# Self attention: sums, values and maxima turned by VectorE, the maxima's rows by DMA, and the steps in a new order

### Which function is being tuned?

```python
def _L1_attn_ref(X, W_qkv, W_out):
    b, s, _ = X.shape
    h, d = (N_HEADS, D_QKV)            # 16, 64
    scale = d ** 0.5
    qkv = X @ W_qkv
    qkv = qkv.reshape(b, s, h, d, 3)
    q, k, v = (qkv[..., 0], qkv[..., 1], qkv[..., 2])
    scores = jnp.einsum('bqhd,bkhd->bhqk', q, k) / scale
    weights = jax.nn.softmax(scores, axis=-1)
    attn = jnp.einsum('bhqk,bkhd->bqhd', weights, v)
    return attn.reshape(b, s, h * d) @ W_out
...
x = x + _L1_attn_ref(_layernorm(x, axis=-1), L1_attn_W_qkv, L1_attn_W_out)
```

### What does the change do?

The maxima of a chunk are written by VectorE to 8 of 32 columns, transposed by VectorE in blocks of 32, and taken to their two rows of `mrow` (now two buffers) by four DMA transfers; the steps `ma` and `mb` are gone from TensorE, ScalarE and the ring. The sums are transposed by VectorE ahead of the reciprocal, which then takes one column of each block; the values are transposed out of PSUM by VectorE in place of ScalarE's copy, multiplied by the broadcast reciprocal, and transposed back into OT. `av` waits for each tile's exponential and not for all four. The order of steps comes from a table of times, ten units a chunk, with the maxima's products begun 15 units ahead of the chunk, and VectorE has an order of its own, shifted by `LATER`.

```diff
+    LATER = {"max": 0.00, "rows": -0.70, "av": 1.30, "scale": -1.10}
...
+            for k, t in enumerate((0.00, 1.90, 4.00, 6.40)):
+                add(o + t, "exact", c * NT + k, NC * NT)
+            add(o + 8.10, "av", c, NC)
+        for c in range(NC + 3):
+            o = 10.0 * c
+            for i, t in enumerate((-15.00, -11.30, -9.70, -8.10)):
+                at_chunk(c, o + t, "max", c * NT + i, NC * NT)
+            at_chunk(c, o - 5.70, "rows", c, NC)
+            at_chunk(c, o - 19.60, "half", c, NC)
+            at_chunk(c, o - 17.60, "q", c, NC)
+            at_chunk(c, o - 17.60, "k", c, NC)
+            at_chunk(c, o + 21.60, "scale", c, NC) if c < NC - 2 else None
+            if c < NC - 1:
+                at_chunk(c, o + (14.50 if c in (3, 4) else 14.60), "sum", c, NC)
+        at_chunk(0, 27.00, "stat", 1, 1)
+        at_chunk(0, 38.70, "htok", 1, 1)
+        for n in range(KC):
+            add(56.30 + 0.1 * n, "norm", KC + n, KC)
+        for c in range(NC):
+            turns = ((c, 5.90), (c, 10.00)) if c >= 6 else ((c, 4.70),) if c not in (4, 5) else ()
+            for m, (_, t) in enumerate(turns):
+                n = NT + c if c < NT else HALF * NT + 2 * (c - 6) + m
+                add(10.0 * c + t, "va", n, HALF * NT)
+                add(10.0 * c + t, "vb", n, HALF * NT)
+        end = 10.0 * NC
+        add(end, "scale", NC - 2, NC)
+        add(end - 0.10, "sum", NC - 1, NC)
+        add(end + 6.30, "scale", NC - 1, NC)
         for i in range(NT):
-            add("out", i, NT)
-        return steps
-
-    BANKED = ("q", "k", "va", "vb", "norm", "ma", "mb", "sum", "av", "out")
-    FULL = ("q", "k", "va", "vb", "norm", "ma", "mb", "sum", "out")
+            add(end + 5.30 + 0.1 * i, "out", i, NT)
+        return [st for _, _, st in sorted(found)], [st for _, _, st in sorted((t + LATER.get(st[0], 0.0), n, st) for t, n, st in found)]
...
+        nmax, nmax_T = s.sb("nmax", [P, 32], F32R), s.sb("nmax_T", [P, 32], F32R)
...
-                elif kind == "ma":
-                    halves = [free_bank(pe, b, order, (which, n, rel)) for which in ("ma", "mb")]
-                    reach(pe, maxed, "max", b, order, ("max", n * NT + NT - 1, rel))
-                    for i in range(NT):
-                        m_up, m_low = (pe.matmul(dst[:, i * D:(i + 1) * D], nmax[rows, i, :], ident_r[rows, rows], start=True, stop=True,
-                                                 skip_group_check=True) for dst, rows in zip(halves, (UPPER, LOWER)))
-                    m_up.then_inc(ring_full.sem, 1)
-                    m_low.then_inc(ring_full.sem, 1)
...
-                        reach(pe, drained["act"], "act", b, order, ("mb", c, rel))
+                        rows_in(pe, b, order, c, rel)
...
-                    exped.wait(pe, b, NT * (n + 1))
                     dst = free_bank(pe, b, order, st)
                     if n in (0, NC // 2):
                         v = n // (NC // 2)
                         reach(pe, drained["dve"], "dve", b, order, ("vb", v * NT + NT - 1, rel))
                     for k in range(NT):
+                        exped.wait(pe, b, NT * n + k + 1)
...
-                elif kind in ("ma", "mb"):
-                    of_half = mrow[:, :].rearrange("p (i h x) -> p h i x", h=2, x=D)[:, int(kind == "mb"), :, :]
-                    act.copy(of_half, src[:, 0:NT * D].rearrange("p (i x) -> p i x", x=D)).then_inc(drained["act"].sem, 1)
...
-                elif kind == "av":
-                    valued.wait(act, b, n + 1)
-                    scaled.wait(act, b, n - 1)
-                    act.copy(Oraw[:, n % 2, :], bank_of(order, st)).then_inc(lifted.sem, 1)
...
-            for st in order.steps:
+            for st in order.vector_order:
...
+                    if i == 0:
+                        turned_max.wait(dve, b, n_rows)
+                    dve.tensor_reduce(nmax[:, i:2 * NT:NT], SM[:, :, :], AX.X, ALU.max, negate=True).then_inc(maxed.sem, 1)
+                elif kind == "rows":
+                    maxed.wait(dve, b, n_max)
+                    rowed.wait(dve, b, MROWS * n_rows)
+                    n_rows += 1
+                    dve.transpose(nmax_T[:, :].bitcast(F32), nmax[:, :].bitcast(F32)).then_inc(turned_max.sem, 1)
...
-                    dve.reciprocal(rcp[:, :], bank_of(order, st)).then_inc(done, 1)
+                    dve.transpose(turned[:, :, :].rearrange("p c x -> p (c x)"), bank_of(order, st)).then_inc(done, 1)
+                    reach(dve, drained["dve"], "dve", b, order, st)
+                    dve.reciprocal(rcp[:, :], turned[:, :, 0]).then_inc(inverted.sem, 1)
+                elif kind == "av":
+                    valued.wait(dve, b, n + 1)
+                    weighed.wait(dve, b, n - 1)
+                    dve.transpose(turned_av[:, n % 2, :, :].rearrange("p c x -> p (c x)"), bank_of(order, st)).then_inc(lifted.sem, 1)
                 elif kind == "scale":
-                    reach(dve, drained["dve"], "dve", b, order, ("sum", n, rel))
+                    inverted.wait(dve, b, n + 1)
                     lifted.wait(dve, b, n + 1)
-                    dve.tensor_tensor(OT[:, n, :], Oraw[:, n % 2, :], rcp[:, :], ALU.mult).then_inc(scaled.sem, 1)
+                    scaled.wait(dve, b, n)
+                    dve.tensor_tensor(turned[:, :, :], turned_av[:, n % 2, :, :], rcp[:, :].unsqueeze(2).to_broadcast([P, NB, BLOCK]),
+                                      ALU.mult).then_inc(weighed.sem, 1)
+                    weighed.wait(dve, b, n + 1)
+                    dve.transpose(OT[:, n, :], turned[:, :, :].rearrange("p c x -> p (c x)")).then_inc(scaled.sem, 1)
...
+        def sync_steps(sp, b, order):
+            for kind, n, rel in order.steps:
+                if kind == "rows":
+                    turned_max.wait(sp, b, order.nth["rows"][(kind, n, rel)])
+                    to = mrow[:, n % 2, :].bitcast(F32).rearrange("p (i a y) -> p i a y", i=NT, y=32)
+                    for a in range(P // 32):
+                        sp.dma_start(to[0:P:D, :, a, :], nmax_T[32 * a:32 * a + 2 * NT, :].bitcast(F32)).then_inc(rowed.sem, 16)
```

More of the change, by code:

```diff
@@ L1338, in __init__ @@
         self.hT_hi, self.hT_lo = s.sb("hT_hi", [P, KC, T], F32R), s.sb("hT_lo", [P, KC, T], F32R)
-        self.nmax, self.ones_r, self.ones = s.sb("nmax", [P, NT, P], F32R), s.sb("ones_r", [P, P], F32R), s.sb("ones", [P, 64])
-        self.ident_r = s.sb("ident_r", [P, P], F32R)
+        self.mrow, self.ones_r, self.ones = s.sb("mrow", [P, 2, T], F32R), s.sb("ones_r", [P, P], F32R), s.sb("ones", [P, 64])
         self.half, self.eps, self.minus = (s.sb(n, [P, NT]) for n in ("half", "eps", "minus"))
@@ L1356, in self_attention, with add @@
     scale = float(D) ** -0.5
+    LATER = {"max": 0.00, "rows": -0.70, "av": 1.30, "scale": -1.10}
     def plan(which):
-        steps = []
-        def add(kind, n, period):
+        found = []
+        def add(time, kind, n, period):
             rel = int(n >= period)
@@ L1365, in add @@
                 return
[L1366 to L1372, removed]
-        for c in range(NC):
[L1375 to L1406, removed]
@@ L1407, in plan, with at_chunk @@
-        add("scale", NC - 2, NC)
-        add("sum", NC - 1, NC)
-        add("scale", NC - 1, NC)
+            if 0 <= time < 10 * NC + 8 and (which == "loop" or (which == "first") == bool(rel)):
+                found.append((time, len(found), (kind, n % period, rel)))
+        def at_chunk(c, time, kind, n, period):
+            if time < 10 * NC:
+                add(time, kind, n, period)
+        for c in range(NC):
+            o = 10.0 * c
+            for k, t in enumerate((0.00, 1.90, 4.00, 6.40)):
+                add(o + t, "exact", c * NT + k, NC * NT)
+            add(o + 8.10, "av", c, NC)
@@ L1417, in self_attention @@
+    BANKED = ("q", "k", "va", "vb", "norm", "sum", "av", "out")
+    FULL = ("q", "k", "va", "vb", "norm", "sum", "out")
     counted = {"ring": lambda kind: kind in FULL,
-               "act": lambda kind: kind in ("va", "ma", "mb"),
-               "dve": lambda kind: kind in FULL and kind not in ("va", "ma", "mb"),
+               "act": lambda kind: kind == "va",
+               "dve": lambda kind: kind in FULL and kind != "va",
                "split": lambda kind: kind in ("q", "k", "norm")}
-    for kind in ("exact", "max", "av", "sum", "half"):
+    for kind in ("exact", "max", "rows", "av", "sum", "half"):
@@ L1427, in __init__ @@
         def __init__(self, which, prev=None):
-            self.steps = plan(which)
+            self.steps, self.vector_order = plan(which)
             self.prev = prev or self
@@ L1445, in self_attention @@
         (wq, wk, wv), (wq_lo, wk_lo, wv_lo), wo = buffers.high, buffers.low, buffers.wo
-        hT_hi, hT_lo, nmax, ones_r, ones = buffers.hT_hi, buffers.hT_lo, buffers.nmax, buffers.ones_r, buffers.ones
```

(52 more changed lines are left out.)

### What does the profiler show before the change?

The page is one execution under the profiler, slowest core; times in us unless marked ns, Lnnn a source line. Parts: engine busy times, 40 slices in busy tenths (PEclk is TensorE's granted clock), DMA queues, the critical chain, the costliest instruction groups (busy, mean ns, idle before and its releaser), DMA issues. The chain is left out here.

```text
span 2951.0 us, 51682 instructions
## 1 busy us (share of the span) xinstructions
PE 2658.3 (90%) x17628; PEld 1631.8 (55%) x17629; DVE 1945.2 (66%) x3269; ACT 1399.1 (47%) x2199; POOL 1107.2 (38%) x854
## 2 busy tenths in 40 slices
PE   7997899999868899999999999999889999857998
PEld 4775333333235556565656565656544454456997
DVE  4776777877668765657575656666546666574555
ACT  2433466666558653434343434343335555443333
POOL 3233323233036343435343434343443333063333
PEclk9998799999879999999999999999989999958999
DMA  5002222222111000000000000000043232146666
GB/s 163 0 0 63 61 59 61 58 61 58 30 58 44 1 1 1 1 1 1 1 1 1 1 1 1 1 1 1 1 113 81 74 79 69 37 138 230 219 211 195
DMA packets 102982, 160.60 MB, mean 54 GB/s; under 512 B 28349, under 2 KB 63432, under 8 KB 97160
## 3 DMA queue, kind: packets, MB, share of 16 engines
q1 hardware_dynamic: 97784, 147.88, 17.5%
q0 software_dynamic: 3408, 8.46, 0.8%
q10 hardware_dynamic: 1600, 1.61, 0.2%
HBM read 91.79 MB, written 14.96 MB: 36 GB/s over the span
## 5 line engine op out<-in xcount | busy, mean ns | idle before, releaser
L1678 DVE TENSOR_REDUCE self_nmax<-self_SM 128x2 fp32r<-128x1024 f32 x256 | 313.3, 1224 | 211.7 <-PE self_SM L1567 211.7
L1656 ACT ACTIVATE self_PT<-self_ST 128x1024 f32<-128x1024 f32 x256 | 262.9, 1027 | 329.4 <-PE self_ST L1592 329.4
L1723 POOL TENSOR_TENSOR self_U<-self_PT 128x1024 f32<-128x1024 f32 x64 | 153.9, 2405 | 613.5 <-ACT self_PT L1656 613.5
L499 DVE TENSOR_REDUCE cross_nmax<-cross_S 128x2 f32<-128x1024 f32 x256 | 310.7, 1222 | 110.2 <-PE cross_S L347 109.2
L444 ACT ACTIVATE cross_PT<-cross_S 128x1024 f32<-128x1024 f32 x256 | 260.0, 1023 | 123.3 <-PE cross_S L358 121.4
L1726 POOL TENSOR_TENSOR self_U<-self_U,self_PT 128x1024 f32<-128x1024 f32 x128 | 303.4, 2371 | 31.9 <-ACT self_PT L1656 27.0
L1602 PE MATMUL self_W<-self_PT,self_V 128*64 128x512 f32 x1024 | 237.4, 606 | 19.6 <-ACT self_PT L1656 14.6
L1146 DVE TENSOR_REDUCE cross_nmax<-cross_S 128x4 f32<-128x1024 f32 x128 | 156.5, 1223 | 133.4 <-PE cross_S L967 133.3
L1698 DVE RECIPROCAL self_rcp<-self_W 128x512 f32<-128x512 f32 x64 | 214.7, 3354 | 33.8 <-PE self_W L1609 33.1
L1083 ACT ACTIVATE cross_PT<-cross_S 128x1024 f32<-128x1024 f32 x128 | 131.0, 1024 | 127.6 <-PE cross_S L983 127.4
L1602 PEld LDWEIGHTS self_W<-self_PT,self_V 128*64 128x64 f32 x1024 | 72.5, 139 | 161.4 <-issue 123.2
(11 more groups left out here) (450 smaller groups left out, 7002.8 us busy)
## 6 DMA issues: line engine op xcount, KB each, us to landing
moe_staged<-in_L_ffn_W SPq DMA_DIRECT2D x36, 1024.0 KB, 6.1
cross_ks<-cross_parts SPq DMA_DIRECT2D x384, 64.0 KB, 2.3
cross_qs<-cross_parts SPq DMA_DIRECT2D x376, 64.0 KB, 2.3
all_x<-in_L_ffn_W SPq DMA_DIRECT2D x14, 1024.0 KB
all_x<-sorted_rows SPq DMA_DIRECT2D x83, 130.0 KB, 2.1
cross_cT<-in_ctx_T SPq DMA_DIRECT2D x16, 512.0 KB, 4.6
sorted_rows<-all_spare_row SPq DMA_DIRECT2D x1, 5460.0 KB, 23.8
all_x<-in_x SPq DMA_DIRECT2D x8, 512.0 KB, 4.0
```

Source lines behind the costliest of these rows:

```text
L499: dve.tensor_reduce(nmax[:, g % 2, 0:R, n % PER_G], S[:, slot[st], :, :], AX.X, ALU.max, negate=True).then_inc(s_maxed, 1)
L1656: act.activation(PT[:, k, :, :], ST[:, :, :], ACT.Exp).then_inc(exped.sem, 1)
L1678: dve.tensor_reduce(nmax[:, i, 0:P:D], SM[:, :, :], AX.X, ALU.max, negate=True).then_inc(maxed.sem, 1)
L1723: pool.tensor_tensor(U[:, c % 2, :, :], PT[:, 0, :, :], PT[:, 1, :, :], ALU.add).then_inc(added.sem, 1)
```

### What were the times without the change?

| | before |
|---|---|
| time, median of 3 runs | 2952.5 us (2951.55 to 2956.18) |
| the profiled execution: time, span | 2952.82 us, 2951.0 us |
| TensorE, VectorE, ScalarE, GpSimd busy over the span | 90%, 66%, 47%, 38% |
| self attention, first and last rough score product | 1022.5 and 2108.0 us |
| of 136 us in it (1160 to 1296): TensorE, VectorE, ScalarE, GpSimd busy | 127.14, 87.20, 56.99, 58.79 us |
| granted TensorE clock there | 1.00 |

### What was expected?

The prediction took TensorE to bound the self attention. It summed 37 + 14 + 12 + 8 = 71 us, less a few for new waits, to 66 us, giving 2886 us, between 2855 and 2918.

### What happened to the run time?

Change in run time: -2.4%.

| | before | after |
|---|---|---|
| time, median | 2952.87 us (2951.55 to 2956.18) | 2881.2 us (2875.84 to 2888.93) |
| span of the profiled execution | 2951.0 us | 2878.2 us |
| ratio of the times, 95% interval | | 0.9758 (0.9734 to 0.9782) |

The self attention, from its first score tile to the start of its last output product, took 1034.8 to 2144.2 us before and 1034.6 to 2075.3 us after: 1109.4 against 1040.7 us, so 68.7 of the 72.8 us of the span lie in it. Of the other 4, 3.9 lie behind the stage, where the two kernels are alike; in the eight profiles of this document that stretch takes 802.6 to 807.6 us whatever the kernel, so spans of single executions differ by up to 5 us for no reason of the change.

A forecast was written before the change was run, and what follows sets the result against it.

The forecast's parts named there:

- TensorE bounds the stage, and at full clock: Self attention, 1160 to 1296 us: TensorE busy 127.14 of 136 us at full clock, VectorE only 87.20.
- 37.3 us of work removed, almost all of it gained: Turning of the maxima, moved from TensorE to VectorE and small transfers: 37 us counted as gain.
- the value product by tile: Value product no longer waits for the fourth exponential before its first tile: 8 of 14.6 us counted as gain.
- the long reciprocal: VectorE's 3354 ns reciprocal replaced: 14 us of TensorE's ring bank waits gone, and 12 of 23.8 us for sooner maxima.
- the 9.1 us for ScalarE's copies ahead of the sums: TensorE's waits for ScalarE's copies ahead of the sums: they change place with the new order, counted as nothing.
- the rows land in time under the new order: Small transfers that carry the turned maxima have over half a chunk, some 9 of 16 us, to land.
- VectorE's own order would hold TensorE for some 1.2 us in each chunk: Strongest opposing case: a maximum or bank held behind a waiting VectorE operation, 64 chunks, 77 us, about 2958 us.
- the gain of the order: New order of steps: no gain counted, only a few us taken off for its own waits, bank waits above all.

### Why the total was right and its terms were not

The forecast was 2886 us and the time 2881.2 (before 2952.87), a ratio of 0.9758 (0.9734 to 0.9782). The total held by luck: its terms were read as independent, they are not, and their errors made each other up.

Some words first. A chunk is two heads of a batch, worked in four tiles. The value product multiplies the exponentials of all four tiles by the values. The rows are the negated maxima of a chunk, brought to the place where TensorE adds them to the scores. The stage is the self attention, from its first score product to its last output product. The change was built up from the kernel before in steps, and parts of it were undone:

| kernel | ratio to before, 95% interval | stage, us |
|---|---|---|
| before | | 1109.4 |
| rows by VectorE and DMA alone, old order | 0.9982 (0.9969 to 0.9995) | 1099.4 |
| and sums and values turned on VectorE | 0.9979 (0.9965 to 0.9993) | 1101.5 |
| and the value product waiting tile by tile | 0.9819 (0.9798 to 0.984) | 1056.8 |
| and the new order: the kernel after | 0.9758 (0.9734 to 0.9782) | 1040.7 |
| after, but waiting for all four exponentials | 1.0037 (1.0021 to 1.0053) | 1120.0 |
| after, with idle products as many as the removed ones | 0.9854 (0.9826 to 0.9882) | 1067.8 |
| after, with the long reciprocal and ScalarE's copy | 0.974 (0.9711 to 0.9769) | 1035.0 |

**The main cause of the gain** is that TensorE, which bounds the self attention, goes on to the value product without waiting for the fourth exponential of the chunk. This takes two things together: the products that turned the maxima leave the place between the last score product and the value product, and the value product waits for each tile's exponential instead of for all four. Over the 64 chunks TensorE spent 160.8 us between the starts of those two products before, 125.9 with the rows by DMA alone, and 83.8 with the wait by tile added. These two parts and the turning of sums and values, which by itself gave nothing, took 52.6 of the 68.7 us off the stage, and the new order the other 16.1. By the ratios of the times the four steps are about 5, 1, 47 and 18 us. From the other end, the kernel after with the wait for all four put back took 2965.46 us, with TensorE waiting 76.3 us for the exponentials: the stage is 79.3 us longer.

**Right: TensorE bounds the stage, and at full clock.** It was busy 127.14 of 136 us before and 132.92 after, and 27.5 us of span were lost again when as many idle products as the removed ones were put into the kernel after.

**Wrong in mechanism and size: "37.3 us of work removed, almost all of it gained".** With the 14.3 us of bank waits that went with it, the work came to 51.6 us, and its removal alone gained 10.0 us of the stage and about 5 us of the time. It came back in two places. The products had covered part of TensorE's wait for the fourth exponential, which grew from 14.6 to 34.1 us when they went, so that the stretch between the last score product and the value product became only 34.9 us shorter. And the rows landed late: TensorE waited 24.8 us for them. When the sums and values were turned as well, that wait fell to 6.4 us and others grew, by 13.0 us for the maxima and 7.9 us for the batch's last values. So the old order gave the time back in one form or another. Even where no wait takes it in, the work is worth 27.5 us and not 37.3.

**Right in effect, too small by far, and for another reason: the value product by tile.** The forecast was 8 of the 14.6 us that the trace showed. It measured 44.7 us of the stage in the old order, because the wait it removes is not the one of before, but the one that the rest of the change makes. In the new order, where the value product stands right behind the fourth score tile in every chunk, it is worth 79.3 us.

**Wrong: the long reciprocal.** 14 us for the bank it held and 12 us for maxima that came late were put down to it. With the 3.35 us reciprocal and ScalarE's copy put back into the kernel after, the time was 2878.53 us, the same within the measurement; in the old order the turning made no difference either (0.9982 and 0.9979 of before). The wait for the maxima stayed at 20.1 us of 23.8. This fits what the traces show of VectorE: ahead of its maxima it was idle for 211.7 us of the stage before and 200.6 after, waiting for TensorE. The bank wait did go, but with the maxima's products that had waited in the ring, which needed no shorter reciprocal.

**Counted at nothing, and gone: the 9.1 us for ScalarE's copies ahead of the sums.** They are in no list once the maxima's products and ScalarE's two copies of them are out, already in the old order. Which of the two did it was not separated.

**Right in kind: the rows land in time under the new order.** No wait for them is in the list of the kernel after. In the old order they were late: with the rows alone a transpose began at 1264.40 us and the first score product, waiting for the rows, at 1267.82, so 3.4 us for the transpose, four transfers and their completion.

**Not borne out: that VectorE's own order would hold TensorE for some 1.2 us in each chunk.** TensorE's longest wait for the maxima was 0.5 us after. The only wait for a bank of the ring was 4.7 us, at the ends of the batches.

**Left out: the gain of the order.** It was given only a cost of about 5 us. It brought 16.1 us of the stage (21.1 of the span): the wait for the rows went from 14.6 us to nothing, and the wait at the batch's end from 14.9 to 4.7. So the total came right because two terms that were too large (the work, the reciprocal) were made up by two that were too small (the wait by tile, the order). The wait by tile was not tried alone on the kernel before; its trace, with 14.6 us of that wait, would put it at about that, which is an estimate. Nor was it tried with the rows alone; that the turning is of no use there too is inferred from the kernel after, where undoing it cost nothing.

The Trainium skill bears on this in two places. "Perfetto Trace Analysis", section Optimization Strategy, says to take the engine that bounds, find its gaps and see which semaphore ends each. This case's traces agree, with 80 us of listed gaps before and 33 after. They also show that such a list held for one arrangement only: the gap of 14.6 us became 34.1 when the work ahead of it was taken away. "VectorE: DVE Perf Modes", section Rules for kernel authors, recommends VectorE for transposes within blocks of 32 by 32 as the fastest way. The trace after has 202 ns for 128x32 and 703 to 711 ns for 128x512, and no run here times another way of turning the same blocks. Here the speed of the sums and values on VectorE did not reach the end time, as VectorE had idle time anyway.

### What carries over to other kernels?

Before counting work taken off the bounding engine as gained, look at two things: what comes next on that engine, and how soon the replacement delivers. If the next work waits for something which the removed work was covering, the time comes back as a longer wait, and the two must be changed together; if the replacement is late, it comes back as a new wait. Here 37.3 us of products and 14.3 us of waits gave 10.0 us of the stage alone, and 52.6 us with the turning and a wait by tile added. An operation that is long on an engine with idle time (3.35 us here) is worth shortening only if the bounding engine's wait list names it at a place where nothing else will be waiting in its stead.

### What did the runs show of the hardware?

- 512 products of 64 rows by 64 columns showed 37.2 us of busy time and cost 27.5 us of span when added, about a quarter less, while TensorE's waits stayed as they were.
- The maxima of a chunk, turned on VectorE and moved by four transfers of 1 KB, took 3.4 us from the transpose's start to the product that waited, in a stretch with almost no other DMA traffic (1 GB/s).
- VectorE's reciprocal took 3354 ns on 128x512 and 254 ns on 128x16, and a transpose of 128x512 about 705 ns whether from PSUM (703 and 706) or from SBUF (711).
